# All subtractions of the expert tiles on VectorE, none on GpSimd

### Which function is being tuned?

```python
logits = xf @ router_w.T
probs = jax.nn.sigmoid(logits.astype(jnp.float32))
topw, sel = jax.lax.top_k(probs, TOP_K)
topw = topw / (topw.sum(-1, keepdims=True) + 1e-20)
...
combine = jnp.sum(topw[:, :, None] * onehot, axis=1)
h = jnp.einsum('td,edw->tew', xf, W1e)
h = jnp.square(jax.nn.relu(h))
y = jnp.einsum('tew,ewd->ted', h, W2e)
out = jnp.einsum('ted,te->td', y, combine)
```

### What was edited?

In `experts`, the subtraction that makes `w2_lo` and the one that makes `hid_lo` of chunk 2 are issued by VectorE and no longer by GpSimd. On VectorE `w2_lo` of the next tile comes after the square of chunk 2, and `hid_lo` of every chunk comes after the square of the next chunk. The two semaphores that counted the low parts of the two engines become one. GpSimd keeps the two copies and the scatters.

```diff
--- before.py
+++ after.py
@@ -69,7 +69,6 @@
 
 W = max(WIDTHS)
 FW = W // P
-POOL_F = 2
 ROW = D + 2 * E
 CAP = T
 NT = 2 * T // TB + E - 1
@@ -1369,26 +1368,11 @@
         g_hi, g_lo = sem("g_hi"), sem("g_lo")
         w1h_done, w1l_done, w2h_done, w2l_done = (sem(f"{n}_done") for n in ("w1h", "w1l", "w2h", "w2l"))
         u_mm, relu_done, hid_done, d_mm = sem("u_mm"), sem("relu_done"), sem("hid_done"), sem("d_mm")
-        hi_done, lo_done, pool_lo = sem("hi_done"), sem("lo_done"), sem("pool_lo")
+        hi_done, lo_done = sem("hi_done"), sem("lo_done")
         y_done = sem("y_done")
         added = sem("added")
 
         NQ = FW * NT
-
-        def low_parts_done(engine, q):
-            i, f = divmod(q, FW)
-            engine.wait_ge(lo_done, (FW - 1) * i + f + 1 - (f >= POOL_F))
-            if f >= POOL_F:
-                engine.wait_ge(pool_lo, i + 1)
-            elif i:
-                engine.wait_ge(pool_lo, i)
-
-        def low_part(engine, ops, q):
-            engine.wait_ge(hi_done, q + 1)
-            if q >= HB:
-                engine.wait_ge(d_mm, q - HB + 1)
-            ops.tensor_tensor(hid_lo[q % HB][:, :], hid[q % HB][:, :], hid_hi[q % HB][:, :].bitcast(F32),
-                              ALU.subtract).then_inc(pool_lo if q % FW == POOL_F else lo_done, 1)
 
         with nc.Block() as block:
             @block.sync
@@ -1419,14 +1403,6 @@
                     nc.gpsimd.tensor_copy(to[i % 3][:, :], xg[p][:, :, D + E:D + E + 1].squeeze(2).bitcast(I32)
                                           ).then_inc(tail_done, 1)
 
-                def w2_low(i, e):
-                    p = i % 2
-                    pool.wait_ge(w2h_done, i + 1)
-                    if i >= 2:
-                        pool.wait_ge(d_mm, FW * (i - 1))
-                    nc.gpsimd.tensor_tensor(w2_lo[p][:, :, :], w2_raw[:, bass.ds(e, 1), :, :].squeeze(1),
-                                            w2_hi[p][:, :, :].bitcast(F32), ALU.subtract).then_inc(w2l_done, 1)
-
                 def add(i):
                     p = i % 2
                     pool.wait_ge(y_done, TT * (i + 1))
@@ -1442,15 +1418,10 @@
                     pool.reg_load(reg, tiles[0:1, i, 1:2])
                     return pool.snap(reg, min_val=0, max_val=E - 1)
 
-                e = expert(0)
-                tails(0, e)
-                w2_low(0, e)
+                tails(0, expert(0))
                 for i in range(NT):
                     if i + 1 < NT:
-                        e = expert(i + 1)
-                        tails(i + 1, e)
-                        w2_low(i + 1, e)
-                    low_part(pool, nc.gpsimd, FW * i + POOL_F)
+                        tails(i + 1, expert(i + 1))
                     if i:
                         add(i - 1)
                 add(NT - 1)
@@ -1546,6 +1517,21 @@
                     nc.vector.tensor_tensor(w1_lo[p][:, :, :], w1_raw[:, :, bass.ds(e, 1), :].squeeze(2),
                                             w1_hi[p][:, :, :].bitcast(F32), ALU.subtract).then_inc(w1l_done, 1)
 
+                def w2_low(i, e):
+                    p = i % 2
+                    dve.wait_ge(w2h_done, i + 1)
+                    if i >= 2:
+                        dve.wait_ge(d_mm, FW * (i - 1))
+                    nc.vector.tensor_tensor(w2_lo[p][:, :, :], w2_raw[:, bass.ds(e, 1), :, :].squeeze(1),
+                                            w2_hi[p][:, :, :].bitcast(F32), ALU.subtract).then_inc(w2l_done, 1)
+
+                def low_part(q):
+                    dve.wait_ge(hi_done, q + 1)
+                    if q >= HB:
+                        dve.wait_ge(d_mm, q - HB + 1)
+                    nc.vector.tensor_tensor(hid_lo[q % HB][:, :], hid[q % HB][:, :], hid_hi[q % HB][:, :].bitcast(F32),
+                                            ALU.subtract).then_inc(lo_done, 1)
+
                 def low_rows(i):
                     p = i % 2
                     if i >= 2:
@@ -1558,23 +1544,27 @@
                 def square(q):
                     dve.wait_ge(relu_done, q + 1)
                     if q >= HB:
-                        low_parts_done(dve, q - HB)
+                        dve.wait_ge(lo_done, q - HB + 1)
                     nc.vector.tensor_tensor(hid[q % HB][:, :], relu[q % HB][:, :], relu[q % HB][:, :], ALU.mult
                                             ).then_inc(hid_done, 1)
 
-                w1_low(0, expert(0))
+                e = expert(0)
+                w1_low(0, e)
                 low_rows(0)
+                w2_low(0, e)
                 for q in range(NQ):
                     i, f = divmod(q, FW)
                     square(q)
-                    if q and (q - 1) % FW != POOL_F:
-                        low_part(dve, nc.vector, q - 1)
+                    if q:
+                        low_part(q - 1)
                     if f == 0 and i + 1 < NT:
-                        w1_low(i + 1, expert(i + 1))
+                        e = expert(i + 1)
+                        w1_low(i + 1, e)
                     if f == 1 and i + 1 < NT:
                         low_rows(i + 1)
-                if (NQ - 1) % FW != POOL_F:
-                    low_part(dve, nc.vector, NQ - 1)
+                    if f == 2 and i + 1 < NT:
+                        w2_low(i + 1, e)
+                low_part(NQ - 1)
 
             @block.tensor
             def _(pe):
@@ -1610,7 +1600,7 @@
                 def down(q):
                     i, f = divmod(q, FW)
                     p = i % 2
-                    low_parts_done(pe, q)
+                    pe.wait_ge(lo_done, q + 1)
                     if f == 0:
                         pe.wait_ge(w2l_done, i + 1)
                         if i >= 2:
```

### What did one profiled run look like?

One profiled execution on the slowest core, in us unless ns is written; L12 is line 12 of the kernel. 1 busy time (PEld: TensorE's weight loads), 2 busy tenths in 40 slices (PEclk: granted clock), 3 DMA queues, 4 the chain that ended last, 5 costly groups with the idle time before them and its releaser, 6 DMA issues. The chain is left out here.

```text
span 3113.4 us, 63741 instructions
## 1 busy us (share of the span) xinstructions
PE 2644.1 (85%) x16384; PEld 1411.9 (45%) x16384; DVE 2278.2 (73%) x5241; ACT 1720.8 (55%) x3557; POOL 812.4 (26%) x673
## 2 busy tenths in 40 slices
PE   6867999999999999999999999845656688888880
PEld 5751333333333333333333333235555577777770
DVE  6988988887988888897888888037666566666662
ACT  3650467766776667676667677821211365555550
POOL 2223111111100000000000000015454477777773
PEclk8995799999999999999999999966666699999995
DMA  4886544554421022012202200044443244444437
GB/s 150 285 270 178 177 157 154 185 178 154 162 88 56 21 70 67 31 44 68 67 14 65 67 13 9 15 148 150 153 156 119 77 72 76 73 70 71 70 58 234
DMA packets 229815, 332.45 MB, mean 107 GB/s; under 512 B 27472, under 2 KB 170064, under 8 KB 229456
## 3 DMA queue, kind: packets, MB, share of 16 engines
q1 hardware_dynamic: 165184, 200.83, 20.8%
q0 software_dynamic: 47376, 110.68, 13.6%
q10 hardware_dynamic: 16896, 16.78, 1.7%
HBM read 140.23 MB, written 187.20 MB: 105 GB/s over the span
## 5 line engine op out<-in xcount | busy, mean ns | idle before, releaser
L735 ACT ACTIVATE probs<-ps 128x512 f32<-128x512 f32 (+3 forms) x2560 | 1174.2, 540 | 614.1 <-PE ps L829 368.3
L764 DVE TENSOR_REDUCE early<-ps 128x1 f32<-128x512 f32 x1536 | 1004.9, 686 | 131.3 <-PE ps L807 111.9
L807 PE MATMUL ps<-ks,qs 96*128 96x512 bf16 (+3 forms) x2560 | 888.7, 365 | 57.8 <-POOL ks L698 30.6
L825 PE MATMUL ps<-qs,ks 99*128 99x512 bf16 (+3 forms) x2560 | 833.2, 352 | 29.6 <-ACT probs L735 18.6
L842 PE MATMUL ps<-probs,vs 128*32 128x512 f32 (+3 forms) x5120 | 602.0, 542 | 0.0
L760 DVE CUSTOM_DVE_ANT_0 junk<-ps,causal 128x128 bf16<-128x128 f32 (+3 forms) x1024 | 487.2, 484 | 78.1 <-PE ps L807 66.3
L807 PEld LDWEIGHTS ps<-ks,qs 96*128 96x128 bf16 x2560 | 248.1, 98 | 641.8 <-DVE early L764 227.4
L825 PEld LDWEIGHTS ps<-qs,ks 99*128 99x128 bf16 x2560 | 247.1, 98 | 329.4 <-ACT probs L735 196.3
L1030 POOL MEMSET w_raw<- 128x2048 f32 x1 | 1.8, 1809 | 1178.5 <-POOLq L619 1178.5
L1562 DVE TENSOR_TENSOR hid<-relu 128x512 f32<-128x512 f32 x156 | 175.9, 1135 | 165.8 <-ACT relu L1504 165.7
L1437 POOL DMA_INDIRECT acc<-y,to x156 | 267.0, 1711 | 48.2 <-issue 43.5
(11 more groups left out here) (178 smaller groups left out, 3397.4 us busy)
## 6 DMA issues: line engine op xcount, KB each, us to landing
rows_out<-empty POOLq DMA_DIRECT2D x129, 544.0 KB, 3.4
xg<-rows_out SPq DMA_DIRECT2D x39, 544.0 KB, 3.7
v_ones<-vt SPq DMA_DIRECT2D x16, 1024.0 KB, 6.0
vs<-v_ones SPq DMA_DIRECT2D x16, 1024.0 KB, 6.1
contexts<-ctx_out SPq DMA_DIRECT2D x64, 256.0 KB
q_parts<-parts SPq DMA_DIRECT2D x32, 384.0 KB, 3.8
k_parts<-parts SPq DMA_DIRECT2D x32, 384.0 KB, 4.3
qs<-q_parts SPq DMA_DIRECT2D x64, 192.0 KB, 3.1
```

The lines of the kernel that those rows point to most:

```text
L735: nc.scalar.activation(probs[u % PB][:, h, q0:TB], bank(n % SB)[:, q0:TB], ACT.Exp, scale=SCALE).then_inc(exp_done[p], 1)
L764: nc.vector.tensor_reduce(early[:, h, t, k0 // CW:k0 // CW + 1], tile, AX.X, ALU.max).then_inc(max_done[p], 1)
L807: mm = nc.tensor.matmul(bank(4 + c % MS * (CW // 512), CW // 512)[:, m0:m0 + n], qs[p][0:STACK, h, t * P:(t + 1) * P], ks[p][0:STACK, h, k ...
L825: mm = nc.tensor.matmul(bank(n % SB)[:, q0:TB], ks[p][:, h, kt * P:(kt + 1) * P], qs[p][:, h, j * TB + q0:(j + 1) * TB], start=True, stop= ...
```

### What were the times without the change?

| of the profiled execution | before |
|---|---|
| its own time | 3114.99 us |
| span | 3113.4 us |
| stretch of full expert tiles, 2525 to 3028 us: TensorE busy | 432.33 of 503 us |
| VectorE busy there | 322.78 us |
| ScalarE busy there | 288.67 us |
| GpSimd busy there | 383.66 us |
| granted TensorE clock there | 0.95 |
| scatter issue on GpSimd (L1437), 4 for each tile | 1711 ns mean |
| low part of rows on VectorE (L1555), 2 for each tile | 683 ns mean |

### What happened to the run time?

Run time went down by 3.9%.

The kernel after takes 3000.66 us (median of 4 runs, 2998.05 to 3001.69) against 3122.57 us before; the ratio is 0.9609 (95% interval 0.9592 to 0.9625). The change makes the kernel 3.9% faster.

The account below looks back on a forecast made before the run. TensorE's products were taken to bound a tile at 12.3 us, 12.8 with hand-overs: 2.4 us less for about 35 tiles, 84 us, plus some 4 at the end; 3122.8 - 88 gives 3035 us, range 3010 to 3063.

Parts of the forecast that it names:

- direct wait: Rival explanation tested by the experiments: TensorE's own wait for GpSimd's late `hid_lo` set the pace; no chance given.
- TensorE should set the pace, and the change lets it.: Full expert tiles: TensorE should set the pace but is held up, 15.2 us a tile against 12.3 for its products.
- The wait for `hid_lo` as what holds TensorE up.: Down products of chunk 2 wait 2.1 us a tile for GpSimd's `hid_lo`; the change takes this away.
- GpSimd's own cycle of some 11 us after the change.: Four scatters of about 1.9 us, the landing and two copies come to some 11 us, staying under TensorE.
- VectorE's 9.3 us a tile, and its long operations gone.: VectorE's work totals 9.3 us a tile, under TensorE's 12.3; its operations of 2.87 to 3.16 us should go.
- The strongest way to a slower kernel: VectorE's operations stay stretched and set a pace of 16 us a tile, about 3152 us; chance of slower 0.03.
- 12.8 us for a tile after the change.: A full expert tile takes 12.8 us: the products' 12.3 and something for hand-overs; 2.4 us less than before.
- the products' bound: TensorE's least time a tile: four chunks' up and down at 2.82 us each, with the transposes, 12.3 us.
- the 0.5 us added for hand-overs on ScalarE: Allowance between the products' 12.3 us and the tile's 12.8, because ScalarE's order leaves little room.
- 4 us at the end of the stage.: End of the experts' stage: some 4 us saved because GpSimd no longer trails.

### Why the prediction had the direction right and the size too small

The main cause of the result is GpSimd's loop. Before the change GpSimd did one thing after another for each tile: wait for the landing of the scatters, two copies, `w2_lo` (2.40 us), `hid_lo` (1.72 us), four scatters, wait for the landing again. One round took 15.13 us in the mean, and in the long run no tile could take less. With both subtractions gone the loop alone would need 10.2 to 10.7 us, and TensorE took over as the slowest: a tile takes 12.14 us in the steady part, and the mean round is 12.16 us. 38 rounds of 15.13 - 12.16 us are 113 of the 117.0 us between the two profiled spans.

Two runs together show that it is the loop; each of them alone leaves one rival. Moving the making of `w2_lo` ahead of the wait for the landing, with every subtraction still on GpSimd, brought the kernel before from 3124.57 to 3051.88 us, while VectorE stayed busy for 9.9 us a tile (9.8 before); so it was not VectorE's stretched operations that held the kernel up, though a shorter direct wait could still explain it. Two subtractions put back on GpSimd in the kernel after, into tiles that nothing reads, raised it from 3000.66 to 3081.16 us, though no engine waits for them; so it takes no direct wait. And with the longer of these two moved ahead of the wait for the landing the kernel took 3057.45 us, 24 us less, although VectorE was then busy for 11.3 us a tile and not for 9.6.

- *"TensorE should set the pace, and the change lets it."* Right. After the change TensorE is busy in 466.00 of 466.00 us of the stage.
- *The wait for `hid_lo` as what holds TensorE up.* Right as the place where the lost time shows (2.1 us a tile), wrong as the thing to price. Moving `hid_lo` alone took that wait away, and the kernel still took 3055.16 us, 55 us above the kernel after: TensorE then waited for GpSimd's `w2_lo` instead and began 0.10 us after its end in 27 of the 39 tiles. Moving `w2_lo` alone left `hid_lo` with GpSimd and got 3025.47. The prediction saw that GpSimd comes late, but not that GpSimd's round of 15.1 us was the period of the tile. That this did not spoil the number is luck: the sum was the period before (15.2 us) less a period that TensorE's products bound, and neither term asks what the wait is made of.
- *GpSimd's own cycle of some 11 us after the change.* Right: 10.2 to 10.7 us without the wait for y, so it does not pace the kernel any more.
- *VectorE's 9.3 us a tile, and its long operations gone.* Right: 329.65 us over 39 tiles is 8.5 us, and no square or low part of a hidden chunk lasts over 0.74 us, where some had lasted 2.9 us. The strongest way to a slower kernel, VectorE as stretched as before, needed GpSimd's subtractions beside it, and they had gone. The Trainium skill says the same in "GPSIMD Engine Reference", section "Key points": GpSimd shares its SBUF interfaces with VectorE and contends with instructions that have two SBUF inputs. The traces agree: with a GpSimd subtraction beside it a square took 2.86 us, without one 0.69. The same section calls VectorE about twice as fast for elementwise work, and so it is here, 1.21 us against 2.40 for weight parts of 128x1024.
- *The step that failed: 12.8 us for a tile after the change.* It measured 12.14 us. The smaller part of the error is the products' bound, put at 12.3 us with the transposes at their duration of 1.04 us; the next product starts 0.79 us after them, because matmuls overlap, and the bound is 12.07 us. The larger part is the 0.5 us added for hand-overs on ScalarE, of which 0.07 us was found: TensorE had no idle time left in the stage, and ScalarE itself was still idle for 2.25 us a tile ahead of `w2_hi`. So a tile gained 2.97 us in the mean where 2.4 were forecast, which is 22 us over 38 rounds; that there are 38 rounds and not 35 is another 7. The last 5 us of the 34 between 3035 and 3000.66 are no term of the forecast: the timed runs of the two kernels lie 121.9 us apart, their profiled executions 117.0.
- *4 us at the end of the stage.* Mis-sized: what follows the last product took 69.4 us in place of 70.4.

The clock deserves its own line. The windows view of the kernel before, around one of TensorE's long waits (each engine's busy time with its count, in the order of TensorE's matmuls, its weight loads, VectorE, ScalarE, GpSimd, then granted clock, DMA share, GB/s):

```profile
2660.00:2665.00 5.00, 1.00 (x7) 0.99 (x7) 5.00 (x3) 1.11 (x2) 4.84 (x3) 0.94 0.38 111
2665.00:2670.00 5.00, 5.00 (x28) 4.75 (x28) 1.33 (x3) 1.20 (x2) 4.09 (x4) 0.72 0.47 56
```

TensorE worked for 1.00 of 5 us, and in the next 5 us, with work all the time, the granted clock was 0.72 on average, that is a mixture of its two levels, 1.2 and 2.4 GHz; it got through 28 matmuls there where the kernel after gets through 33 to 39. So a wait cost more than its length. From the first down product to the last TensorE took 580 us before and 466 after; of these 114 us 78 were idle time and 36 were busy time. A mean clock of 0.95 over 580 us is worth about 29 of these 36 us, if the lower clock fell on busy time alone; that is an estimate, and the rest is not accounted for. The Trainium skill puts it as "activity releases the throttle" ("TensorE: Matmul & The Clock Gate", Part 1), and these rows agree.

What is not settled: how much of the 15 us round before was itself contention. GpSimd's `hid_lo` had a median of 1.72 us before and 1.30 with `w2_lo` moved off, so there was some; no run had all of GpSimd's work without VectorE's beside it.

### What carries over to other kernels?

When one engine waits for a small product of another, follow the second engine round its whole loop before pricing the wait: if the loop's round equals the period of the kernel, each microsecond taken out of the loop counts, whoever consumes it, until the next engine becomes the slowest. Work of an in-order engine that needs nothing from a wait belongs ahead of it, and a change of order alone can then give more than half of what moving the work gives (73 of 122 us here). Taking away the wait that the trace shows may only move it to the next product of the same engine. Take the bound of a chain of matmuls from the distance of their starts in a stretch without gaps, not from their durations, and expect it to be reached when nothing else is in the way.

### What did the runs show of the hardware?

- A VectorE operation with two SBUF inputs that meets a GpSimd subtraction can be held for most of its length: a square grew from 0.69 to 2.86 us beside a spare subtraction of 2.49 us. In the kernel before, the 194 squares and low parts of hidden chunks on VectorE that met no subtraction of GpSimd took at most 0.71 us, and the 79 that met one up to 2.94. The low parts of the rows, which read one input from PSUM, took at most 0.69 us in every run, also in the 18 cases in which a GpSimd subtraction ran beside them. It goes both ways: that subtraction's median was 1.89 us in one place and 2.48 us in the other, and a GpSimd copy of 4 elements a partition took 0.18 us or up to 1.19.
- A GpSimd subtraction of a tile from itself (128x1024, float32) took 1.89 us, one of two different tiles 2.34 at the least. Why was not looked into.
- A scatter of 128 rows that adds into DRAM landed 3.5 to 5.6 us after it started (median 3.8) before the change, so one that waits for the landing idles GpSimd for about 2.4 us a round, as long as a `w2_lo`.
